# Dense features written into the unused rows of the pair matrix by a predicated copy

**Trace summary.** How to read it: one execution, slowest core, us unless ns; L and a number is a source line. 1 busy time by engine, 2 the same in 40 slices (tenths; PEclk the granted TensorE clock), 3 DMA queues, 4 the chain that set the end, 5 groups by cost and what they waited for, 6 DMA issues and landing times.

```text
span 121.4 us, 3882 instructions
## 1 busy us (share of the span) xinstructions
PE 111.1 (92%) x1606; PEld 94.5 (78%) x1606; DVE 90.9 (75%) x216; ACT 87.3 (72%) x210; POOL 77.6 (64%) x78
## 2 busy tenths in 40 slices
PE   4939998999999999999999899999999979797993
PEld 4926765778888888888897798989798859696990
DVE  3077979999999997979906699994999498729001
ACT  4055997395895979979596889866998599368322
POOL 2777788868777787778777677777767774000000
PEclk9997799999999999999999999999999999999999
DMA  2899967896979879699412122221212122000000
GB/s 65 255 396 396 324 189 279 212 381 151 313 258 259 338 177 297 124 225 367 117 43 69 45 69 50 57 57 49 69 45 65 51 62 59 0 5 0 0 0 1
DMA packets 8035, 17.96 MB, mean 148 GB/s; under 512 B 3153, under 2 KB 3921, under 8 KB 7890
## 3 DMA queue, kind: packets, MB, share of 16 engines
q1 hardware_dynamic: 5282, 12.93, 32.4%
q0 software_dynamic: 2304, 4.72, 14.7%
q10 hardware_dynamic: 432, 0.07, 0.3%
HBM read 17.45 MB, written 0.00 MB: 144 GB/s over the span
## 4 chain that ended last, share of the span: by engine, by line
PE 80%; ACT 8%; DMA 5%; issue 3%; DVE 2%; SPq 1%; DVEq 0%; ACTq 0%
PE hidden_ps L561 23%; PE gram_ps L561 17%; PE gram_ps L618 10%; PE hidden_ps L630 10%; PE turned L544 7%; ACT pairs L469 5%; DMA whole<-hot_tables_dram 5%; PE turned L630 3%; PE hidden_ps L602 2%; PE hidden_ps L647 2%; PE gram_ps L602 2%; PE gram_ps L696 1%; PE hidden_ps L654 1%; PE hidden_ps L526 1%; DVE one_hot L335 1%
## 5 line engine op out<-in xcount | busy, mean ns | idle before, releaser
L296 POOL DMA_INDIRECT rows<-table_dram,row_idx x72 | 76.9, 1068 | 23.5 <-issue 21.3
L335 DVE TENSOR_SCALAR one_hot<-hot_id,numbers_sb 128x1024 fp32r<-128x1024 int32 (+1 forms) x56 | 35.3, 685 | 4.5 <-DMA hot_id<-hot_ids_dram 3.0
L371 DVE COPY_PREDICATED pairs<-behind_sb,gram_ps 32x64 f32<-32x64 int32 x128 | 28.8, 225 | 9.1 <-ACT pairs L469 7.4
L469 ACT COPY pairs<-gram_ps 32x64 f32<-32x64 f32 x128 | 26.0, 203 | 6.6 <-PE gram_ps L618 4.8
L411 ACT CAST high<-whole 128x1024 fp32r<-128x1024 f32 x14 | 14.3, 1049 | 13.3 <-DMA whole<-hot_tables_dram 6.2
L342 DVE TENSOR_TENSOR low<-whole,high 128x1024 fp32r<-128x1024 f32 x14 | 17.0, 1217 | 2.2 <-ACT high L411 2.1
L561 PE MATMUL hidden_ps<-one_hot,high 128*128 128x512 f32 x49 | 16.4, 415 | 2.0 <-ACT high L411 2.0
L561 PE MATMUL hidden_ps<-one_hot,low 128*128 128x512 f32 x49 | 16.4, 416 | 0.1
L618 PE MATMUL gram_ps<-emb_t 128*32 128x32 f32 x1024 | 13.8, 199 | 2.2 <-ACT emb_t L312 1.0
L618 PEld LDWEIGHTS gram_ps<-emb_t 128*32 128x32 f32 x1024 | 11.5, 109 | 5.0 <-issue 3.2
L561 PE MATMUL gram_ps<-one_hot,high 128*128 128x512 f32 x42 | 12.8, 397 | 0.5 <-DVE one_hot L335 0.5
(11 more groups left out here) (66 smaller groups left out, 122.9 us busy)
## 6 DMA issues: line engine op xcount, KB each, us to landing
whole<-hot_tables_dram SPq DMA_DIRECT2D x14, 512.0 KB, 5.8
hot_id<-hot_ids_dram SPq DMA_DIRECT2D x6, 512.0 KB, 4.6
rows<-table_dram,row_idx POOLq DMA_INDIRECT x72, 3.6
w_sb<-w_dram SPq DMA_DIRECT2D x1, 1024.0 KB, 7.1
hot_id<-hot_ids_dram SPq DMA_DIRECT2D x2, 256.0 KB, 4.7
w_sb<-w_dram SPq DMA_DIRECT2D x1, 512.0 KB, 9.1
parts_sb<-spread_high SPq DMA_DIRECT2D x4, 32.0 KB
parts_sb<-spread_low SPq DMA_DIRECT2D x4, 32.0 KB
```

Source lines behind the costliest of these rows:

```text
L296: pool.indirect_dma_start(rows[:, place * GATHERS + k, :], None, table, bass.IndirectOffsetOnAxis(row_idx[:, u * GATHERS + k:u * GATHERS + ...
L335: nc.vector.tensor_scalar(one_hot_of(j, c, n), hot_id[j % 2][:, 0:n], numbers_sb[:, c:c + 1], None, ALU.is_equal).then_inc(one_hot_ready, 1)
L371: last = nc.vector.copy_predicated(dst, mask.broadcast_to([QUAD, CHUNKS, GROUPS]), src)
L469: last = nc.scalar.copy(dst, src)
```

**Starting point.**

| What | Value |
|---|---|
| median of 3 runs | 123.85 us (122.95 to 124.66) |
| the profiled execution, its own time | 123.2 us |
| span of that execution in the trace | 121.4 us |
| mean granted TensorE clock | 0.986 |
| busy: PE, DVE, ACT, POOL | 111.1, 90.9, 87.3, 77.6 us |
| PE busy from 20 to 60 us of the span | 39.66 of 40 us |
| unit 1: predicated copies of its second block, then layer 1 starts | from 83.85 for 3.81 us, 87.97 us |
| unit 2: predicated copies of its second block, then layer 1 starts | from 96.31 for 3.82 us, 100.28 us |
| first compare on VectorE | starts at 5.99 us, after 2.98 us idle |

**Reference program.**

```python
e = jnp.stack([tbl_0[ids[:, 0]], ..., tbl_31[ids[:, 31]]], axis=1)   # 512 x 32 x 128
dot = jnp.einsum('bnd,bmd->bnm', e, e)
z = dot[:, iu, ju]                                  # upper triangle, 496 pairs
h = jnp.concatenate([z, dense_ctx], axis=1)         # 496 + 16 = 512 inputs
h = jnp.maximum(h @ W_top1 + b_top1, 0.0)           # 512 x 512
h = jnp.maximum(h @ W_top2 + b_top2, 0.0)           # 512 x 256
y = h @ W_top3                                      # 256 x 1
```

**Modification.** The dense features are loaded into a cleared buffer in the layout of the pairs (128 x 4 x 512), each at one of the 16 unused rows, and a predicated copy over all 128 partitions writes them into the pairs: one of 512 elements per partition for the first two blocks, then one of 256 per block. The weights of the dense features take the place of the zeros. Layer 1 waits for these copies, the Gram blocks only for `choose`. The high and low parts, their DMAs and casts, and the fifth contraction are gone.

```diff
-        behind_sb = sb("behind_sb", [P, CHUNKS], I32)
-
-        spread_sb = sb("spread_sb", [P, 2, SPREAD])
-        spread_high = sb("spread_high", [P, 2, SPREAD], F32R)
-        spread_low = sb("spread_low", [P, 2, SPREAD])
-
-
-        parts_sb = sb("parts_sb", [P, 2, n_batch])
-        dense_parts = sb("dense_parts", [P, n_batch], F32R)
-        w1_dense_parts = sb("w1_dense_parts", [P, n_h1], F32R)
+
+        masks_sb = sb("masks_sb", [P, 2, CHUNKS], I32)
+        dense_sb = sb("dense_sb", [P, CHUNKS, n_batch])
...
-            def place_parts():
-                sp.wait_ge(dense_rounded, 1)
-                sp.wait_ge(dense_split, 1)
-                high_bits = spread_high[:].bitcast(F32)
-                for which, order in ((0, (high_bits, high_bits, spread_low, spread_low)),
-                                     (1, (high_bits, spread_low, high_bits, spread_low))):
-                    for group, part in enumerate(order):
-                        rows_of_group = parts_sb[group * n_dense:(group + 1) * n_dense, which, :]
-                        sp.dma_start(rows_of_group.rearrange("r (b s) -> r b s", s=SPREAD), part[:, which, :]
-                                     ).then_inc(parts_in, 16)
+            def load_dense():
+
+                sp.wait_ge(dense_cleared, 1)
+                for c in range(CHUNKS):
+                    first = c * NQ
+                    sp.dma_start(dense_sb[first:first + (NQ - 1) * (QUAD + 1) + 1:QUAD + 1, c, :],
+                                 dense[first:first + NQ, :]).then_inc(dense_in, 16)
...
-            nc.vector.memset(parts_sb[NQ * n_dense:, :, :], 0.0).then_inc(parts_cleared, 1)
             dve.wait_ge(ids_in, 16)
             nc.vector.tensor_tensor(row_idx[:], ids_firsts_sb[:, 0, :], ids_firsts_sb[:, 1, :], ALU.add
                                     ).then_inc(rows_known, 1)
+            nc.vector.memset(dense_sb[:], 0.0).then_inc(dense_cleared, 1)
...
-                if j == 1:
-                    dve.wait_ge(dense_rounded, 1)
-                    nc.vector.tensor_tensor(spread_low[:], spread_sb[:], spread_high[:].bitcast(F32), ALU.subtract
-                                            ).then_inc(dense_split, 1)
...
-                        mask = behind_sb[q * QUAD:(q + 1) * QUAD, :].rearrange("p (c o) -> p c o", o=1)
+                        mask = masks_sb[q * QUAD:(q + 1) * QUAD, 0, :].rearrange("p (c o) -> p c o", o=1)
                         last = nc.vector.copy_predicated(dst, mask.broadcast_to([QUAD, CHUNKS, GROUPS]), src)
-                last.then_inc(pairs_ready, 1)
+                last.then_inc(chosen, 1)
+
+            def insert_dense(first, last):
+
+                dve.wait_ge(chosen, last + 1)
+                samples = slice(first * BLOCK, (last + 1) * BLOCK)
+                mask = masks_sb[:, 1, :].rearrange("p (c o) -> p c o", o=1)
+                nc.vector.copy_predicated(pairs[:, :, samples],
+                                          mask.broadcast_to([P, CHUNKS, (last + 1 - first) * BLOCK]),
+                                          dense_sb[:, :, samples]).then_inc(pairs_ready, last + 1 - first)
 
             dve.wait_ge(duo_done, DUOS)
             place_last(nc.vector.tensor_copy, 0).then_inc(last_placed, 1)
 
-            dve.wait_ge(behind_in, 16)
+            dve.wait_ge(masks_in, 16)
+            dve.wait_ge(dense_in, 16 * CHUNKS)
             copy_sets(2)
             choose(0)
             choose(1)
+            insert_dense(0, 1)
             copy_sets(3)
             choose(2)
             copy_sets(4)
+            insert_dense(2, 2)
             choose(3)
+            insert_dense(3, 3)
             copy_sets(5)
             choose(4)
             copy_sets(6)
+            insert_dense(4, 4)
             choose(5)
+            insert_dense(5, 5)
             choose(6)
             copy_sets(7)
+            insert_dense(6, 6)
             choose(7)
+            insert_dense(7, 7)
...
-            act.wait_ge(dense_in, 16)
-            nc.scalar.copy(spread_high[:], spread_sb[:]).then_inc(dense_rounded, 1)
...
-                if j == DUOS - 3:
-                    act.wait_ge(parts_cleared, 1)
-                    act.wait_ge(parts_in, 16 * 2 * NQ)
-                    nc.scalar.copy(dense_parts[:], parts_sb[:, 0, :])
-                    nc.scalar.copy(w1_dense_parts[:], parts_sb[:, 1, :]).then_inc(parts_ready, 1)
...
-                    pe.wait_ge(pairs_ready, u - 1)
+                    pe.wait_ge(chosen, u - 1)
...
-                pe.wait_ge(parts_ready, 1)
                 pe.wait_ge(pairs_ready, 2 * v + 2)
                 samples = slice(v * UNIT, (v + 1) * UNIT)
                 for m in range(M1):
                     columns = slice(m * P, (m + 1) * P)
                     for c in range(CHUNKS):
 
-                        nc.tensor.matmul(sums[m], w1_sb[:, c, columns], pairs[:, c, samples],
-                                         start=(c == 0 and (m == 0 or tile_done is not None)), stop=False,
-                                         skip_group_check=True)
-                    last = nc.tensor.matmul(sums[m], w1_dense_parts[:, columns], dense_parts[:, samples],
-                                            start=False, stop=True, skip_group_check=True)
+                        last = nc.tensor.matmul(sums[m], w1_sb[:, c, columns], pairs[:, c, samples],
+                                                start=(c == 0 and (m == 0 or tile_done is not None)),
+                                                stop=(c == CHUNKS - 1), skip_group_check=True)
...
-    placed = np.where((j == k)[:, :, None], 0, w1[row_of[slots[partner], slots[j]]])
+    w1_dense = w1[n_pairs:]
+    assert w1_dense.shape[0] == HALF
+    placed = np.where((j == k)[:, :, None], w1_dense[:, None, :], w1[row_of[slots[partner], slots[j]]])
...
+    masks = np.stack([behind, j == k]).astype(np.int32).reshape(2, CHUNKS, NQ, FEATS).transpose(2, 3, 0, 1)
```

More of the change, by code:

```diff
@@ L49 @@
 CHUNKS = HALF // NQ
-SPREAD = 64
 WARM_UP = 11
@@ L85, in vector_copies, with build_tower @@
     return z + 1 - scalar_copies(z)
-def build_tower(nc, table, ids_firsts, hot_tables, hot_ids, row_numbers, dense_spread, w1, behind, w2,
+def build_tower(nc, table, ids_firsts, hot_tables, hot_ids, row_numbers, dense, w1, masks, w2,
                 biases_w3, out):
@@ L91, in build_tower @@
     n_h1, n_h2 = w2.shape
-    n_dense = P * SPREAD // n_batch
     assert n_h1 == n_batch
@@ L168, in build_tower @@
         numbers_in = sem("numbers_in")
+        dense_cleared = sem("dense_cleared")
         dense_in = sem("dense_in")
[L170 to L175, removed]
+        masks_in = sem("masks_in")
         weights_in = sem("weights_in")
@@ L201, in build_tower @@
         tile_moved = sem("tile_moved")
+        chosen = sem("chosen")
         pairs_ready = sem("pairs_ready")
@@ L271, in _ @@
                 if j + 2 == DUOS:
-                    place_parts()
+                    load_dense()
             sp.dma_start(w1_sb[:], w1.rearrange("p (c n) -> p c n", c=CHUNKS)).then_inc(weights_in, 16)
             sp.dma_start(w2_sb[:], w2.rearrange("(k p) n -> p k n", p=P)).then_inc(weights_in, 16)
-            sp.dma_start(behind_sb[:], behind).then_inc(behind_in, 16)
+            sp.dma_start(masks_sb[:], masks.rearrange("p (a c) -> p a c", a=2)).then_inc(masks_in, 16)
             sp.wait_ge(y_ready, units)
@@ L406, in _ @@
             act.dma_start(biases_w3_sb[:], biases_w3).then_inc(weights_in, 16)
-            act.dma_start(spread_sb[:], dense_spread.rearrange("p (a s) -> p a s", a=2)).then_inc(dense_in, 16)
             def round_high(i):
@@ L733 @@
     row_of[i, j] = row_of[j, i] = np.arange(n_pairs)
-    staged = i // NQ >= CHUNKS
     k = np.arange(HALF)[:, None]
@@ L738 @@
     partner = np.where(behind, k, k + HALF)
-    placed = np.where((j == k)[:, :, None], 0, w1[row_of[slots[partner], slots[j]]])
+    w1_dense = w1[n_pairs:]
+    assert w1_dense.shape[0] == HALF
+    placed = np.where((j == k)[:, :, None], w1_dense[:, None, :], w1[row_of[slots[partner], slots[j]]])
     placed = placed.reshape(CHUNKS, NQ, FEATS, -1).transpose(1, 2, 0, 3)
-    behind = behind.astype(np.int32).reshape(CHUNKS, NQ, FEATS).transpose(1, 2, 0)
+    masks = np.stack([behind, j == k]).astype(np.int32).reshape(2, CHUNKS, NQ, FEATS).transpose(2, 3, 0, 1)
     row_numbers = np.arange(P * HOT_CHUNKS, dtype=np.float32).reshape(P, HOT_CHUNKS)
@@ L751 @@
         "row_numbers_dram": row_numbers,
-        "dense_spread_dram": np.concatenate([a["dense_ctx"].T.reshape(P, SPREAD), w1[n_pairs:].reshape(P, SPREAD)], axis=1),
+        "dense_dram": np.ascontiguousarray(a["dense_ctx"].T),
         "w1_dram": placed.astype(w1.dtype).reshape(P, -1),
-        "behind_dram": np.ascontiguousarray(behind.reshape(P, CHUNKS)),
+        "masks_dram": np.ascontiguousarray(masks.reshape(P, 2 * CHUNKS)),
         "w2_dram": a["W_top2"],
```

**After the run.** About level: a run takes 0.42% less time than it did.

The changed kernel takes 123.03 us (median of 20 runs, 122.3 to 124.48), the kernel before 123.55 us (20 runs, 122.64 to 124.66). The ratio is 0.9958, 95% interval 0.9941 to 0.9974: about 0.5 us faster, small, but outside the noise.

A forecast was written before the change was run, and what follows sets the result against it. From 66 us on, TensorE, ScalarE and VectorE handing blocks to one another set the time; 1.45 us of longer layer 1 waits against 1.0 us saved put the end about 0.45 us later, at 124.3 us (range 123.2 to 125.4).

The forecast's parts named there:

- 123.85 us: Starting time of the forecast: the kernel before in its first three runs; the forecast of 124.3 us lies 0.45 us above.
- The casts and DMAs that go lie under a full TensorE in the lookups and give nothing: In the lookups: removing the old dense parts' casts and DMAs saves nothing, because TensorE is full there.
- The inserts go onto the path at every unit: Between `choose` and layer 1: each unit waits longer, about 0.6, 0.15, 0.35 and 0.35 us, together 1.45 us.
- estimates of 0.43 and 0.70: On VectorE: an insert takes 0.43 us for 256 elements and 0.70 us for 512, at about 1.06 ns each.
- the start of 130 ns in that estimate: VectorE subtraction: some 130 ns of start taken off 1217 ns for 1024 elements, leaving about 1.06 ns per element.
- The rival, inserts at 225 ns per 64 elements: Inserts at 0.9 and 1.8 us, waits about 4.1 us, time near 127.0 us; chance of over 2% slower 0.06.
- the forecast's own margins: Slack between `choose` and layer 1, taken off the inserts' cost; units 1 and 2 have 0.31 and 0.15 us.
- The fifth contraction, for the dense features: In layer 1: removing it saves 0.06 us each, four per unit and sixteen in all, 1.0 us.
- The sum for the blocks: Blocks from 66 us on: 1.45 us of added waits against 1.0 us saved, the end about 0.45 us later.
- The memset fitted VectorE's early idle time: Early on VectorE: the larger memset, about 1.8 us, fits into 2.98 us of idle time.

The follow-up runs named there:

- the first experiments: The first four follow-up kernels, each with one part left out or put back, run beside 29 runs of the kernel before, median 123.50 us.

**Why the prediction was wrong.**

The forecast was 0.45 us slower; the kernel became about 0.5 us faster (123.03 us against 123.55, ratio 0.9958). **The main cause is outside the blocks that the forecast summed up: the change also takes the preparation of the old dense parts out of the lookups, and that was on the path.** With only that preparation left out of the kernel before, it took 123.16 us, 0.9968 of the kernel before (0.9942 to 0.9994); with its load, cast and subtraction put back, unused, into the changed kernel, that took 123.77 us, 1.0015 (0.9985 to 1.0046), and the gain was gone. The summed-up blocks became 0.2 us slower, so the preparation had to give some 0.7 us; one subtraction and one load account for about 0.4 us of it (below), and the rest, with ScalarE's 0.29 us cast that no run tested alone, is open.

The granted clock does not explain the gain: over the executions at a mean granted clock of 0.986 alone, the changed kernel's median is 123.01 us (13 executions), that of the kernel before beside the experiments 123.63 and 123.58 us (21 and 15). The forecast also started from 123.85 us, 0.3 us above the median of 20 runs of the kernel before.

Point by point:

- **"The casts and DMAs that go lie under a full TensorE in the lookups and give nothing": this step failed.** TensorE is full from 23 us on, but until then it waits for VectorE's compares, and the forecast did not speak of VectorE's own 0.28 us subtraction at all. It stood between the last low part of the second lookup stage and the third stage's first compare; that compare now comes 0.20 us sooner after the low part, and TensorE goes on after 0.45 us instead of 0.60. Four such subtractions put into the changed kernel moved the compare by 0.81 us and brought the time back to 123.46 us, level with the kernel before. Rows that point to it were there in the list by shape of the kernel before (busy us, mean ns of one, idle before), 0.5 us in which TensorE waited for VectorE's compares, though in the stage before this one, and the subtraction:

```profile
L561 PE MATMUL gram_ps<-one_hot,high 128*128 128x512 f32 x42 | 12.8, 397 | 0.5 <-DVE one_hot L335 0.5
...
L354 DVE TENSOR_TENSOR spread_low<-spread_sb,spread_high 128x128 f32<-128x128 f32 x1 | 0.3, 278 | 0.0
```

- The casts and placing DMAs late in the lookups gave nothing that shows: from the third stage's start to the turning of block 2, near the end of the lookups, TensorE took 37.70 us before and 37.65 us after.
- The early 64 KB load of the dense features probably has a part in it. Four of them put into the changed kernel cost some 0.8 us by the ratios, 0.2 us each if they cost alike; a single one was not run alone. How, the trace did not show.
- The inserts go onto the path at every unit: right. Their sizes were 0.45 and 0.73 us for estimates of 0.43 and 0.70; the start of 130 ns in that estimate stood in no row, and the subtractions of 128 and 1024 elements (278 and 1217 ns) give 144 ns. The rival, inserts at 225 ns per 64 elements, did not come true; its waits add up to 3.9 us by the forecast's own margins, not 4.1. Without the inserts the changed kernel took 122.09 us, about 1 us less; by the traces of the blocks 1.1 us.
- The fifth contraction, for the dense features, was mis-sized. The 0.06 us that the chain of waits gives one of its 16 products is what that added to the end of its neighbour. A unit's layer 1 now takes 3.64 us from its start to the next work of TensorE (76.23 to 79.88 us, 88.41 to 92.05) where it took 4.04 (75.59 to 79.63), so 0.40 us for four, 0.10 each, 1.6 us in all instead of 1.0. Layer 1 is paced by its weight loads, on the weight-load timeline of the kernel before:

```profile
75.56 0.97 PEld L630 LDWEIGHTS hidden_ps<-pairs,w_sb 128*128 128x128 f32 x8
76.45 0.19 PEld L633 LDWEIGHTS hidden_ps<-dense_parts,w_dense_parts 128*128 128x128 f32 x1
76.56 0.97 PEld L630 LDWEIGHTS hidden_ps<-pairs,w_sb 128*128 128x128 f32 x8
```

  Eight loads step by 0.89 / 8 = 0.11 us, and the dense one takes a step of 0.11 us like any other. The Trainium skill, "TensorE: Matmul & The Clock Gate", section "LDWEIGHTS (loading the stationary operand)", puts a load at its columns over 1.2 GHz, 107 ns for 128; this trace agrees.
- The sum for the blocks came out with the right sign: 52.25 us against 52.05 from the first choosing copy to the end, 0.2 us slower where 0.45 was forecast. That is in part luck: not all of the 1.6 us got through, for without inserts the blocks were 0.9 us shorter than before, which happens to be near the forecast's 1.0 us, and the inserts cost 1.1 us there instead of 1.45. Where the rest is swallowed was not isolated; TensorE's waits for ScalarE in the blocks, 1.0 and 1.6 us, are the same before and after.
- The memset fitted VectorE's early idle time: right, 1.76 us, done before the first compare.

**What to carry to other kernels.**

When a change removes a feature, follow its whole supply chain back to the start and look at each of its instructions for the wait that it stands ahead of; a 0.3 us instruction on an engine that others wait for can count, here with 0.20 us on VectorE and 0.15 us on TensorE, even in a stage whose average belongs to another engine. Do not take the size of a matmul from its piece in the chain of waits; take the start-to-start step of the weight loads and products. When a gain and a loss of 1 us each nearly cancel, two single traces say nothing on the sum, but stretches between two fixed events in them do.

**What the runs showed of the hardware.**

A predicated copy from SBUF costs (734 - 450) / 256 = 1.11 ns per further element and some 0.17 us at the start; the 225 ns of the 32x64 copies from PSUM lie near the same line (0.17 + 64 x 1.11 ns = 0.24 us).

In the kernel before and the changed one, TensorE's granted clock is low in a stretch of the first lookups, and where that begins differs by execution. Windows of the kernel before (us, busy times, and after POOL the granted clock, DMA share, GB/s):

```profile
9.00:10.00 1.00, 0.91 (x5) 0.46 (x4) 0.69 (x1) 0.69 (x2) 1.00 (x1) 1.00 1.02 414
...
11.00:12.00 1.00, 1.00 (x3) 0.84 (x3) 1.00 (x3) 0.73 (x1) 0.79 (x1) 0.50 1.03 385
```

and of the changed kernel:

```profile
9.00:10.00 1.00, 1.00 (x4) 0.81 (x3) 0.45 (x1) 0.48 (x1) 1.00 (x1) 0.50 1.02 397
...
12.00:13.00 1.00, 1.00 (x6) 0.82 (x5) 1.00 (x3) 0.89 (x1) 1.00 (x1) 1.00 1.02 369
```

A granted 0.50 is 1.2 GHz. TensorE had been idle before the first lookup for 2.00 us in the first trace and 2.55 us in the second. In the execution without inserts, after 1.82 us idle, the clock stayed at 2.4 GHz and the first `choose` came at 66.89 us instead of 67.60 us. Such differences between executions are larger than the whole effect of the change: of the 29 executions of the kernel before beside the first experiments, the 21 at a mean granted clock of 0.986 have a median of 123.63 us, the 5 at 1.0 one of 123.05 us.
